# Transposing DMAs in place of TensorE transposes: attention weights, finished rows and edge counts of a four-layer graph network

## The chip, the cores and the metric

One core of one Trainium2 chip runs the whole program. The metric is the device time of one execution in microseconds (us). The engines are TensorE (PE, matmuls; PEld is its loading of the stationary operand), VectorE (DVE), ScalarE (ACT), GpSimd (POOL) and SyncE (SP, which here only issues DMAs and waits). Each engine runs its own instruction stream in order, and semaphores order the streams against each other.

## What is computed

A graph of N = 1250 nodes with 768 features and 21250 edges passes four residual layers, each followed by a layer norm. The first layer is a softmax aggregation with a two-layer perceptron. The other three are pairs of graph attentions. One attention, cut to what matters, is:

```
h = (x @ W).reshape(N, heads, d_out)
e = leaky_relu(as_n[src] + ad_n[dst], 0.2)
ex = exp(e - segment_max(e, dst)[dst])
out = segment_sum(ex[:, :, None] * h[src], dst) / segment_sum(ex, dst)
```

The kernel computes it densely. The edges become a 1280 x 1280 matrix of counts (T = 10 blocks of 128 nodes, padded), its logarithm is added to the logits, and `segment_sum` becomes a matmul of the exponentials with `h`.

## The kernel before

**A unit** is one head and one block of 128 destination nodes. Its steps are those of the class `Attention`: `upper` (DVE, L880) builds 128 x 1280 logits in `room_logit`, `greatest` (DVE, L890) adds the log counts from `room_logc` (640 KB, loaded by SP for each unit at L938) and finds the row's peak, and `exps` (ACT, L824) takes the exponentials in place. The sums need the source nodes on the partitions, so `turn` (PE, L767) transposes the ten 128 x 128 f32 blocks into PSUM. `highs` (ACT, L840) copies them out of PSUM as f16, `low` (DVE, L899) writes the f16 remainder, and `sums` (PE, L790 to L792) multiplies: for each block hi x hi, hi x lo, lo x hi. `finish` (DVE, L924) scales the sum into a row. `logit`, `pt_hi` and `pt_lo` have two buffers each.

**Five stages use f16 pairs or f32.** `t1a` (four heads of 512 columns, 40 units), `t1b` (one head of 768, 10 units) and `t3b` (one head of 768, 10 units) use the f16 pairs. `t2a`, `t2b` and `t3a` keep f32 weights.

**The four-headed stage** is `wide_attention_then_gat_in`. In its step `s` PE runs, in this order: `att.turn(s + 1)`, `att.sums(s)` (30 matmuls of 512 columns), `turn_row(s - 1)` (L1975, four f32 transposes of the finished row `y`), and `products(s - 2)` (L1992 to L1994, 24 matmuls that project the row with the next layer's weights). ACT writes the high half of the turned row (L2019), DVE the low half (L2068). DVE also applies the ELU (L2080, L2082), adds the projected row to `acc` (L2101), and for the last head computes two scores and a low half more (L2116, L2124). Next-layer weights are split in steps 0 and 1 of each head (L2141).

**The single-headed stages** are `normed_attention_then_gat_in` (`t1b`; each unit also has layer-norm work and, for the first six, the preparation of a weight block on DVE, L1090 and L1094; later units also project rows on PE, L1195 and following) and `last_attention` (`t3b`; per step DVE runs `chain`, `bias_row`, `upper`, `greatest`, `low`, `close`, in this order). In the `t1b` stage SP also loads `x` and the next weights.

**The edge counts** are built in `aggregate`: per block of 128 nodes PE runs `count` (L370, L377, one-hot matmuls fed by DVE), then `products` of the block before (L402, 60 matmuls), then `turn` (L389, ten f16 transposes of `count_h`), which ACT copies to `count_t` in `keep` (L447).

Every one of these orders is written out by hand. No planner moves anything.

Of the kernel before, what the change touches and what calls it, by code (L numbers as in the profile page):

```python
# [13 lines left out]
P = 128  # L14
BANK = 512
# [7 lines left out]
def bass_gnn_kernel(nc: bass.Bass, ins, out: bass.AP):  # L23
# [10 lines left out]
    with root:  # L34
# [43 lines left out]
        def aggregate(x, rows, last_peak, count_t, hi, lo, tcol, shift, bands, low_peak, inv_peak, neg_peak, t_d):  # L78
# [12 lines left out]
            with ExitStack() as ctx:  # L91
# [5 lines left out]
                ident_h = sb(ctx, "ident_h", [P, P], F16)  # L97
# [40 lines left out]
                copied, turned, count_in = sem("g_copied"), sem("g_turned"), sem("g_count_in")  # L138
                summed, saved, logged_den = sem("g_summed"), sem("g_saved"), sem("g_logged_den")
                guessed, chain, banded = sem("g_guessed"), sem("g_chain"), sem("g_banded")  # L140
                N_CONST = 17
                TABLE = 16 + 2 * G
                PEAK = 10
                turned_ps = ps[:, 6 * BANK:6 * BANK + NP // 2].bitcast(F16)

                with nc.Block() as block:
                    @block.gpsimd
                    def _(pool):
# [23 lines left out]
                        pool.wait_ge(consts, 16)  # L172
                        pool.tensor_copy(ident_h[:], ident[:]).then_inc(consts, 1)
# [5 lines left out]
                    def _(sp):  # L179
# [14 lines left out]
                        for i in range(T):  # L194
                            sp.wait_ge(masked, i + 1)
# [148 lines left out]
                    def _(pe):  # L344
# [39 lines left out]
                        def turn(b):  # L384
                            pe.wait_ge(copied, b + 1)
                            if b:
                                pe.wait_ge(count_in, b)
                            for k in range(T):
                                mm = pe.transpose(turned_ps[:, k * P:(k + 1) * P], count_h[:, k * P:(k + 1) * P],  # L389
                                                  ident_h[:])  # L390
                            mm.then_inc(turned, 1)

                        def products(i):
                            pe.wait_ge(count_in, i + 1)
# [17 lines left out]
                        turn(0)  # L412
                        for b in range(1, T):
# [4 lines left out]
                            turn(b)  # L418
# [3 lines left out]
                    def _(act):  # L422
# [3 lines left out]
                        def take(b):  # L426
                            of = ps[:, 0:NP]
                            act.wait_ge(block_done, b + 1)
                            if b:
                                act.wait_ge(turned, b)  # L430
# [13 lines left out]

                        def keep(b):
                            act.wait_ge(turned, b + 1)
                            act.activation(count_t[:, b].rearrange("p k s -> p (k s)"), turned_ps,  # L447
                                           ACT.Copy).then_inc(count_in, 1)
# [34 lines left out]
                        keep(0)  # L483
# [9 lines left out]
                        for b in range(1, T):  # L493
                            take(b)
                            save(b - 1)
                            keep(b)
                            invert(b - 1)
# [166 lines left out]
        EARLY = GROUPS[-1][0]  # L664

# [13 lines left out]
        class Attention:  # L679


            def __init__(self, room, name, H, C, scores, logc_rows, bias_d, loops=True, ring=3, fifths=2, row_buffers=2,
                         after=None):
# [30 lines left out]
                self.inverted = sem(f"{name}_inverted")  # L714
# [2264 lines left out]
```

## Time and profile before

| what | us |
|---|---|
| median of three runs | 2476.51 (2470.5 to 2479.34) |
| the profiled execution | 2475.72 |
| its span, first to last instruction | 2473.8 |
| PE busy | 2317.6 (94%) |
| DVE busy | 1641.8 (66%) |
| ACT busy | 1002.8 (41%) |

The profiled execution lies 0.8 us under the median. A busy PE means that a matmul was in flight. Matmuls overlap, so the time that a piece of PE's work takes is the distance between the starts of two matmuls and not the sum of their durations.

### The profile page before, as it was taken

The numbers are of one execution on the slowest core, as the hardware profiler recorded it, in microseconds if no ns is written. First come the engines' busy times: TensorE is split into PE (matmuls) and PEld (weight loads), VectorE is DVE, ScalarE is ACT, GpSimd is POOL, SyncE is SP. The second block draws the span as 40 slices with busy tenths as digits, with TensorE's granted clock in tenths as the row PEclk, the third lists the DMA queues.
The fourth block names the chain that finished last, engine by engine and source line by source line (L and its number), as shares of the span: only waits on it lengthen the run. The fifth ranks groups of instructions, "written<-read, shape, count | busy, mean of one in ns | idle before, by whom it ended". The sixth has DMA issues, their size and how long they took to land. (4 is left out here: it accounts for less than half of the span.)

```text
span 2473.8 us, 37706 instructions
## 1 busy us (share of the span) xinstructions
PE 2317.6 (94%) x14588; PEld 1543.6 (62%) x14588; DVE 1641.8 (66%) x3248; ACT 1002.8 (41%) x1823; POOL 43.7 (2%) x92
## 2 busy tenths in 40 slices
PE   5799989999989999999898999988999899999998
PEld 2344446654445555555555689978665699997655
DVE  7877555335457777778797587656443579995387
ACT  2533362222124333333332266556321467774231
POOL 0000000000000000000000000000000000000000
PEclk8999999999999999999999999998999999999999
DMA  2111152111012222121141055334000256661021
GB/s 88 45 45 67 45 180 95 35 61 47 10 59 92 92 86 101 54 101 43 50 183 40 1 204 178 118 104 168 33 33 1 100 207 226 230 211 59 33 101 44
DMA packets 59925, 226.82 MB, mean 92 GB/s; under 512 B 7319, under 2 KB 9883, under 8 KB 59626
## 3 DMA queue, kind: packets, MB, share of 16 engines
q1 hardware_dynamic: 55258, 204.06, 23.7%
q0 software_dynamic: 4496, 20.40, 2.6%
q8 instruction: 116, 1.90, 0.3%
q14 instruction: 55, 0.45, 0.1%
HBM read 202.72 MB, written 21.72 MB: 91 GB/s over the span
## 5 line engine op out<-in xcount | busy, mean ns | idle before, releaser
L824 ACT ACTIVATE room_logit<-room_logit,room_peak 128x1280 f32<-128x1280 f32 x200 | 272.6, 1363 | 273.2 <-DVE room_peak L890 271.7
L767 PE MATMUL ps<-ident,room_logit 128*128 128x128 f32 x2000 | 268.2, 283 | 46.8 <-ACT room_logit L824 26.7
L890 DVE CUSTOM_DVE_ANT_0 room_logit<-room_logit,room_logc 128x1280 f32<-128x1280 f32 x186 | 276.2, 1485 | 13.4 <-PEq L54 3.4
L767 PEld LDWEIGHTS ps<-ident,room_logit 128*128 128x128 f32 x2000 | 231.0, 145 | 67.9 <-ACT room_logit L824 42.2
L880 DVE SCALAR_TENSOR_TENSOR room_logit<-room_s_row,room_d_most,room_s_row_fifth 128x1280 f32<-128x1280 f32 x134 | 207.0, 1545 | 10.3 <-PE ps L767 6.8
L788 PE MATMUL ps<-feat,t3a_pt_hi 128*128 128x128 f32 x1600 | 193.5, 276 | 0.1
L788 PEld LDWEIGHTS ps<-feat,t3a_pt_hi 128*128 128x128 f32 x1600 | 186.9, 193 | 0.5 <-issue 0.3
L790 PE MATMUL ps<-slots,t1a_pt_hi 128*128 128x512 f16 x400 | 152.4, 381 | 0.0
L791 PE MATMUL ps<-slots,t1a_pt_hi 128*128 128x512 f16 x400 | 152.2, 380 | 0.0
L792 PE MATMUL ps<-slots,t1a_pt_lo 128*128 128x512 f16 x400 | 152.1, 380 | 0.0
L788 PE MATMUL ps<-feat,t2a_pt_hi 128*128 128x192 f32 x800 | 137.4, 327 | 0.0
L840 ACT ACTIVATE t3a_pt_hi<-ps 128x512 f32<-128x512 f32 (+1 forms) x240 | 109.1, 526 | 60.5 <-PE ps L767 60.4
L788 PEld LDWEIGHTS ps<-feat,t2a_pt_hi 128*128 128x128 f32 x800 | 129.7, 191 | 0.0
L377 PE MATMUL ps<-hot_src,hot_dst 128*128 128x512 f16 (+1 forms) x504 | 102.9, 357 | 0.0
L840 ACT ACTIVATE t1a_pt_hi<-ps 128x512 f16<-128x512 f32 (+1 forms) x120 | 54.5, 525 | 111.2 <-PE ps L767 111.1
L402 PE MATMUL ps<-sm_hi,count_t 128*128 128x512 f16 x300 | 81.8, 382 | 16.4 <-DVE sm_lo L284 14.3
L264 DVE TENSOR_SCALAR hot_src<-iota,edge_cols 128x1280 f16<-128x1280 f16 x168 | 91.8, 547 | 0.0
L899 DVE TENSOR_TENSOR t1a_pt_lo<-ps,t1a_pt_hi 128x512 f16<-128x512 f32 (+1 forms) x120 | 64.9, 595 | 28.4 <-ACT t1a_pt_hi L840 28.4
L402 PE MATMUL ps<-sm_lo,count_t 128*128 128x512 f16 x300 | 81.7, 382 | 0.0
L377 PEld LDWEIGHTS ps<-hot_src,hot_dst 128*128 128x128 f16 x504 | 45.0, 101 | 57.0 <-DVE hot_src L264 21.3
L1814 DVE SCALAR_TENSOR_TENSOR slots<-ps,slots 128x512 f16<-128x512 f32 x40 | 27.6, 691 | 77.5 <-ACT slots L1711 77.5
L1622 PE MATMUL ps<-slots 128*128 128x512 f16 (+1 forms) x240 | 78.2, 326 | 0.0
(383 smaller groups left out, 4981.1 us busy)
## 6 DMA issues: line engine op xcount, KB each, us to landing
room_logc<-logc_d SPq DMA_DIRECT2D x98, 640.0 KB, 3.9
room_logc<-bare_d SPq DMA_DIRECT2D x88, 640.0 KB, 4.0
slots<-in_L_gnn_W_dram SPq DMA_DIRECT2D x42, 256.0 KB, 3.0
room_s_row<-src_rows_d SPq DMA_DIRECT2D x14, 640.0 KB, 5.2
bare_d<-logs SPq DMA_DIRECT2D x10, 640.0 KB, 2.9
logc_d<-logs SPq DMA_DIRECT2D x10, 640.0 KB, 4.2
t2a_logc<-logc_d SPq DMA_DIRECT2D x10, 640.0 KB, 3.8
slots<-in_L_gnn_W_dram SPq DMA_DIRECT2D x12, 384.0 KB, 3.7
```

The costliest lines, as they stand in the source:

```text
L264: v.tensor_scalar(hot_src[:, k], iota[:], edge_cols[:, bass.ds(t + (k + G * P), 1)], None, ALU.is_equal).then_inc(hot_ready, 1)
L377: mm = pe.matmul(ps[:, a:z], hot_dst[:, k], hot_src[:, k, a:z], start=False, stop=False, skip_group_check=True)
L402: mm = pe.matmul(ps[:, OUT0 * BANK + a:OUT0 * BANK + z], count_t[:, i, k], half[:, k, a:z], start=(k == 0 and h == 0), stop=(k == T - 1 an ...
L767: mm = pe.transpose(ps[:, k * P:(k + 1) * P], self.logit[:, u % 2, k * P:(k + 1) * P], ident[:])
L788: mm = pe.matmul(into, self.pt_hi[:, r, k], self.part_hi(k, h, a, z), start=first, stop=last)
L790: pe.matmul(into, self.pt_hi[:, r, k], self.part_hi(k, h, a, z), start=first, stop=False)
L791: pe.matmul(into, self.pt_hi[:, r, k], self.part_lo(k, h, a, z), start=False, stop=False)
L792: mm = pe.matmul(into, self.pt_lo[:, r, k], self.part_hi(k, h, a, z), start=False, stop=last)
L824: act.activation(self.logit[:, u % 2], self.logit[:, u % 2], ACT.Exp, bias=self.peak[:, u % 2:u % 2 + 1], scale=-1.0, accum_out=self.denom ...
L840: act.activation(self.pt_hi[:, u % 2, ka:kz].rearrange("p k n -> p (k n)"), ps[:, ka * P:kz * P], ACT.Copy).then_inc(self.high, 1)
L880: v.scalar_tensor_tensor(out=self.logit[:, u % 2], in0=self.s_row[:, r], scalar=self.d_most[:, h, i:i + 1], in1=self.fifth_rows[h % self.f ...
L890: v.tensor_tensor_reduce(self.logit[:, u % 2], self.logit[:, u % 2], self.logc[slot], -1.0, -NO_EDGE / 10, ALU.add, ALU.min, self.peak[:, ...
```

## The change

`Attention` gets a flag `crossed`, set for `t1a`, `t1b` and `t3b`. For their units from the second on, `highs` and `low` work on the untransposed exponentials: one ACT copy of 128 x 1280 to `p_hi` (f16), and one DVE subtraction to `p_lo`, both from SBUF. A new function `cross` on SP turns each with one transposing DMA of 320 KB into `pt_hi` and `pt_lo`. `turn` issues nothing for those units. `p_hi` and `p_lo` have one buffer each.

```diff
+            def cross(self, sp, u):
+                if u == 0 or u >= self.U:
+                    return
+                if u >= 2:
+                    sp.wait_ge(self.summed, self.NC * (u - 1))
+                sp.wait_ge(self.high, NG + u)
+                sp.dma_start_transpose(out=self.pt_hi[:, u % 2], in_=self.p_hi[:]).then_inc(self.hi_in, 16)
+                sp.wait_ge(self.split, NG + u)
+                sp.dma_start_transpose(out=self.pt_lo[:, u % 2], in_=self.p_lo[:]).then_inc(self.lo_in, 16)
...
             def turn(self, pe, u):
-                if u >= self.U:
+                if u >= self.U or self.crossed and u:
                     return
...
-                        if c == 0:
+                        if c == 0 and not (self.crossed and u):
                             pe.wait_ge(self.taken, NG * u + g + 1)
+                        elif c == 0 and g == 0:
+                            pe.wait_ge(self.hi_in, 16 * u)
+                            pe.wait_ge(self.lo_in, 16 * u)
...
+                if self.crossed and u:
+                    act.wait_ge(self.expd, u + 1)
+                    if u > 1:
+                        act.wait_ge(self.split, NG + u - 1)
+                        act.wait_ge(self.hi_in, 16 * (u - 1))
+                    act.activation(self.p_hi[:], self.logit[:, u % 2], ACT.Copy).then_inc(self.high, 1)
+                    return
...
+                if self.crossed and u:
+                    v.wait_ge(self.high, NG + u)
+                    if u > 1:
+                        v.wait_ge(self.lo_in, 16 * (u - 1))
+                    v.tensor_tensor(self.p_lo[:], self.logit[:, u % 2], self.p_hi[:], ALU.subtract
+                                    ).then_inc(self.split, 1)
+                    return
```

In the four-headed stage the finished row goes the same way: `take_row` (ACT) and `split` (DVE) write `y_hi` and `y_lo` in SBUF, and SP turns each with a DMA of 128 KB.

```diff
-                        for u in range(U):
-                            att.load_unit(sp, u)
+                        def cross_row(n):
+                            if n < 0:
+                                return
+                            if n >= 2:
+                                sp.wait_ge(summed, NO * (n - 1))
+                            sp.wait_ge(high, n + 1)
+                            sp.dma_start_transpose(out=xt_hi[:, n % 2], in_=y_hi[:]).then_inc(xt_hi_in, 16)
+                            sp.wait_ge(low, n + 1)
+                            sp.dma_start_transpose(out=xt_lo[:, n % 2], in_=y_lo[:]).then_inc(xt_lo_in, 16)
+
+                        for u in range(U + 2):
+                            if u < U:
+                                att.load_unit(sp, u)
+                                att.cross(sp, u)
+                            cross_row(u - 2)
```

In `aggregate` the PE transposes (`turn`) and the ACT copy (`keep`) go, and SP issues one transposing DMA per block before it stores the block's logarithms:

```diff
                         for i in range(T):
+                            sp.wait_ge(copied, i + 1)
+                            sp.dma_start_transpose(out=count_t[:, i], in_=count_h[:]).then_inc(count_in, 16)
                             sp.wait_ge(masked, i + 1)
                             sp.dma_start(bare_d[:, i], logs[:, 0:NP]).then_inc(rows_stored, 16)
```

In the `t1b` stage the loads of `x` and of the next weights move from SP's queue to POOL's. The logit steps of all attentions work on 1250 columns where they worked on 1280, and the pads of `room_logit` are set to zero once.

SP's queue in the middle of a head of the four-headed stage, before (`room_logc` is the load of a unit's log counts, `room_s_row` and its `fifth` the load of the next head's scores):

```order
L938 DMA room_logc<-logc_d 128x1280 x10
L942 DMA room_s_row<-src_rows_d 128x1280
L944 DMA room_s_row_fifth<-src_rows_d 128x1280
L938 DMA room_logc<-logc_d 128x1280 x10
```

and the same queue now (`p_hi`, `p_lo` are a unit's weights, `y_hi`, `y_lo` the finished row of two units before):

```order
L950 DMA room_logc<-logc_d 128x1280
L994 DMA_TRANSPOSE t1a_pt_hi<-t1a_p_hi 128x10x128
L996 DMA_TRANSPOSE t1a_pt_lo<-t1a_p_lo 128x10x128
L1978 DMA_TRANSPOSE g_xt_hi<-g_y_hi 128x4x128
L1980 DMA_TRANSPOSE g_xt_lo<-g_y_lo 128x4x128
L950 DMA room_logc<-logc_d 128x1280
L994 DMA_TRANSPOSE t1a_pt_hi<-t1a_p_hi 128x10x128
L996 DMA_TRANSPOSE t1a_pt_lo<-t1a_p_lo 128x10x128
```

A unit had one transfer in this queue, and has five.

PE in the same stage, from the last sums of a unit to the projection of an earlier row, before:

```order
L790 MATMUL ps<-slots,t1a_pt_hi 128x512
L791 MATMUL ps<-slots,t1a_pt_hi 128x512
L792 MATMUL ps<-slots,t1a_pt_lo 128x512
L1975 MATMUL ps<-ident,g_y 128x128 x4
L1992 MATMUL ps<-slots,g_xt_hi 128x512
L1993 MATMUL ps<-slots,g_xt_hi 128x512
```

and now:

```order
L787 MATMUL ps<-slots,t1a_pt_hi 128x512
L788 MATMUL ps<-slots,t1a_pt_hi 128x512
L789 MATMUL ps<-slots,t1a_pt_lo 128x512
L2022 MATMUL ps<-slots,g_xt_hi 128x512
L2023 MATMUL ps<-slots,g_xt_hi 128x512
```

The four transposes of the row are gone, and so are the ten that stood ahead of a unit's sums.

DVE in the last stage, `t3b`, from the bias of a row to the low half of the weights, before:

```order
L880 SCALAR_TENSOR_TENSOR room_logit<-room_s_row,room_d_most,room_s_row_fifth 128x1280
L890 ISA room_logit,room_peak<-room_logit,room_logc 128x1280
L890 ISA room_peak 128x1
L899 TENSOR_TENSOR t3b_pt_lo<-ps,t3b_pt_hi 128x512 x2
L899 TENSOR_TENSOR t3b_pt_lo<-ps,t3b_pt_hi 128x256
```

and now:

```order
L884 SCALAR_TENSOR_TENSOR room_logit<-room_s_row,room_d_most,room_s_row_fifth 128x1250
L895 ISA room_logit,room_peak<-room_logit,room_logc 128x1250
L895 ISA room_peak 128x1
L906 TENSOR_TENSOR t3b_p_lo<-room_logit,t3b_p_hi 128x1280
```

The place of the low half in DVE's order is the same, and a DMA now follows it before PE can start.

## Rows read from the trace of the kernel before

**Rows 1.** The page: busy time and share of the span
```profile
PE 2317.6 (94%) x14588; PEld 1543.6 (62%) x14588; DVE 1641.8 (66%) x3248; ACT 1002.8 (41%) x1823; POOL 43.7 (2%) x92
```

**Rows 2.** Windows: length, then busy (count) per engine, clock, DMA share, GB/s
```profile
745.00:1210.00 465.00, 464.08 (x2628) 264.95 (x2628) 347.56 (x552) 168.12 (x292) 7.50 (x14) 1.00 0.23 77
...
899.00:910.90 11.90, 11.90 (x70) 6.83 (x69) 8.23 (x14) 3.93 (x7) 0.00 (x0) 1.00 0.17 55
...
1152.40:1164.30 11.90, 11.90 (x70) 6.85 (x69) 10.77 (x19) 4.78 (x8) 0.00 (x0) 1.00 0.01 4
1257.20:1269.40 12.20, 10.83 (x70) 6.71 (x68) 11.78 (x39) 3.84 (x8) 0.00 (x0) 1.00 0.33 120
2392.80:2403.60 10.80, 10.80 (x72) 6.92 (x71) 9.46 (x22) 3.18 (x8) 0.00 (x0) 1.00 0.41 125
```

**Rows 3.** Timeline, four-headed stage, PE: start, duration, line
```profile
901.10 0.60 PE L1975 MATMUL ps<-ident,g_y 128*128 128x128 f32 x4
901.54 0.38 PE L1992 MATMUL ps<-slots,g_xt_hi 128*128 128x512 f16 x1
...
905.44 1.25 PE L767 MATMUL ps<-ident,room_logit 128*128 128x128 f32 x10
906.53 0.38 PE L790 MATMUL ps<-slots,t1a_pt_hi 128*128 128x512 f16 x1
```

**Rows 4.** Timeline, four-headed stage, DVE
```profile
906.76 1.62 DVE L899 TENSOR_TENSOR t1a_pt_lo<-ps,t1a_pt_hi 128x512 f16<-128x512 f32 x3 [0.70 <-ACT t1a_pt_hi L840]
908.30 1.54 DVE L880 SCALAR_TENSOR_TENSOR room_logit<-room_s_row,room_d_most,room_s_row_fifth 128x1280 f32<-128x1280 f32 x1
```

**Rows 5.** Timeline, edge stage, PE: transposes of one block's counts
```profile
167.86 0.72 PE L389 MATMUL ps<-ident_h,count_h 128*128 128x128 f16 x10
168.42 1.25 PE L370 MATMUL ps<-lead_src,lead_dst 128*128 128x512 f16 x6
...
178.66 0.22 PE L380 MATMUL ps<-iota,zeros 128*128 128x128 f16 x1
```

**Rows 6.** Timeline, stage t1b, PE: a unit's transposes, with the idle time ahead
```profile
1258.83 1.31 PE L767 MATMUL ps<-ident,room_logit 128*128 128x128 f32 x10 [1.37 <-ACT room_logit L824]
```

**Rows 7.** Timeline, last stage t3b, PE
```profile
2402.58 1.25 PE L767 MATMUL ps<-ident,room_logit 128*128 128x128 f32 x10
2403.67 0.38 PE L790 MATMUL ps<-out,t3b_pt_hi 128*128 128x512 f16 x1
```

**Rows 8.** Timeline, last stage t3b, DVE
```profile
2402.78 0.48 DVE L924 SCALAR_TENSOR_TENSOR x<-ps,t3b_inv,x 128x256 f32<-128x256 f32 x1 [0.88 <-PE ps L792]
...
2408.71 1.62 DVE L899 TENSOR_TENSOR t3b_pt_lo<-ps,t3b_pt_hi 128x512 f16<-128x512 f32 x3
2410.24 0.15 DVE L1331 TENSOR_TENSOR n_tmp<-n_root 128x2 f32<-128x2 f32 x1
```

**Rows 9.** DMA issues of the page: KB each, median us from issue to landing
```profile
room_logc<-logc_d SPq DMA_DIRECT2D x98, 640.0 KB, 3.9
logc_d<-logs SPq DMA_DIRECT2D x10, 64.0 KB, 1.5
```

**Rows 10.** DMA queue in 2376 to 2386 us: packets, MB, share of 16 engines
```profile
q1 hardware_dynamic: 144, 0.66, 19.4%
```

**Rows 11.** The same in 0 to 9 us, where nearly all packets are small
```profile
DMA packets 663, 0.28 MB, mean 32 GB/s; under 512 B 244, under 2 KB 636, under 8 KB 663
...
q1 hardware_dynamic: 663, 0.28, 21.2%
```

**Rows 12.** DVE groups: mean ns of one wide subtraction or minimum from SBUF
```profile
L269 DVE TENSOR_TENSOR logs<-logs,mask 128x1408 f32<-128x1408 f32 x10 | 16.2, 1624 | 18.1 <-ACT logs L443 18.1
```

**Rows 13.** Timeline, ACT, four-headed stage: one exponential per unit
```profile
899.62 1.36 ACT L824 ACTIVATE room_logit<-room_logit,room_peak 128x1280 f32<-128x1280 f32 x1 [4.03 <-DVE room_peak L890]
...
911.52 1.36 ACT L824 ACTIVATE room_logit<-room_logit,room_peak 128x1280 f32<-128x1280 f32 x1 [4.03 <-DVE room_peak L890]
```

More of the change, by code:

```diff
@@ L382, in count @@
                             mm.then_inc(block_done, 1)
[L384 to L391, printed above, removed]
                         def products(i):
-                            pe.wait_ge(count_in, i + 1)
+                            pe.wait_ge(count_in, 16 * (i + 1))
                             if i:
@@ L664, in bass_gnn_kernel @@
         EARLY = GROUPS[-1][0]
+        NODES = [(a, min(z, N)) for a, z in CHUNKS]
         class Room:
@@ L729, in enter @@
                 self.taken = self.split if part_lo else self.high
+                if self.crossed:
+                    self.p_hi = sb(ctx, f"{name}_p_hi", [P, NP], F16)
+                    self.p_lo = sb(ctx, f"{name}_p_lo", [P, NP], F16)
                 if self.scaled_rows:
@@ L736, in acc, with logit_free @@
                 return bank(b, z - a)
+            def logit_free(self, u):
+                return (self.split, NG + u) if self.crossed and u else (self.turned, NG * (u + 1))
             def row_at(self, h):
@@ L747, in spread @@
                 if g == 0 and self.after:
-                    pe.wait_ge(self.after.taken, NG * self.after.U)
+                    if self.after.crossed:
+                        pe.wait_ge(self.after.split, NG)
+                    else:
+                        pe.wait_ge(self.after.taken, NG * self.after.U)
                 for k in range(ka, kz):
@@ L823, in exps @@
                 act.wait_ge(self.logit_done, u + 1)
[L824 removed]
+                act.activation(self.logit[:, u % 2, 0:N], self.logit[:, u % 2, 0:N], ACT.Exp, bias=self.peak[:, u % 2:u % 2 + 1],
                                scale=-1.0, accum_out=self.denom[:, u:u + 1]).then_inc(self.expd, 1)
@@ L854, in first_upper @@
                     if self.after:
-                        v.wait_ge(self.after.turned, NG * (self.after.U - 1))
+                        v.wait_ge(*self.after.logit_free(self.after.U - 2))
                 v.wait_ge(self.fifth_up, c + 1)
@@ L1877, in tile_scores @@
             return lambda i: s[:, bass.ds(i, 1)].rearrange("p o e h -> p (o e) h")
-        t1a = Attention(room, "t1a", H1, C1, scores1, logc_d, ins["L1_gnn_b1"], row_buffers=1)
-        t1b = Attention(room, "t1b", 1, D, scores2, logc_d, ins["L1_gnn_b2"], ring=4, after=t1a)
+        t1a = Attention(room, "t1a", H1, C1, scores1, logc_d, ins["L1_gnn_b1"], row_buffers=1, crossed=True)
+        t1b = Attention(room, "t1b", 1, D, scores2, logc_d, ins["L1_gnn_b2"], ring=4, after=t1a, crossed=True)
         def wide_attention_then_gat_in(att, nxt):
@@ L2225, in _ @@
                             pool.dma_start(rows[:, k], over_partitions(ins[f"L2_gnn_{key}"])).then_inc(rows_in, 16)
+                        for u in range(2, max(T, lin.KT)):
+                            row_and_weights(u)
                     @block.tensor
@@ L2722, in bass_gnn_kernel @@
         f_hi, f_lo = feat5[:, :, 0:D], feat5[:, :, D:2 * D]
-        t3b = Attention(room, "t3b", 1, D, sc5, bare_d, ins["L3_gnn_b2"], loops=False, ring=4, after=t3a)
+        t3b = Attention(room, "t3b", 1, D, sc5, bare_d, ins["L3_gnn_b2"], loops=False, ring=4, after=t3a, crossed=True)
         def gat_then_gat_in_turned(att, nxt):
@@ L2887, in _ @@
                             att.load_unit(sp, u)
+                            att.cross(sp, u)
                         for i in range(T):
```

101 lines of the change are left out of this document (44 added, 57 removed).

## The prediction

> **What bounds the kernel now.** I read the shares first: PE is busy in 94% of the span and DVE in 66% [rows 1]. Then the windows, since a share over the whole span hides the stages. In the four-headed stage (745 to 1210 us, 40 units) PE is busy for 464 of 465 us [rows 2]. One of its units, from one exponential to the next, takes 11.90 us [rows 13], with PE busy all of it, DVE 8.23 and ACT 3.93 [rows 2]. So this stage is PE's alone, and what is taken off PE comes off the time as long as nothing else reaches 11.9. For its last ten units DVE is at 10.77 of 11.90 [rows 2]: close behind. In stage t1b a unit takes 12.20 us with DVE busy for 11.78, PE for 10.83 [rows 2]: DVE sets the pace, and PE waits for the exponential before its transposes (1.37 us) [rows 6]. In the last stage PE is busy for all of a unit and DVE for 9.46 of 10.80 [rows 2]. In the edge stage PE goes from the products into the transposes and on into the next count without a gap [rows 5].
>
> **What leaves PE.** The ten transposes of a unit end where the sums begin: 906.53 - 905.44 = 1.09 us. The four of a finished row take 901.54 - 901.10 = 0.44 us [rows 3]. In the last stage it is again 1.09 us [rows 7], and in the edge stage 168.42 - 167.86 = 0.56 us for a block [rows 5].
>
> **What it costs to turn by DMA** no row of this trace shows, so it is bounded. A unit of the four-headed stage moves 2 x 320 + 2 x 128 = 896 KB, the work of 2.8 transfers of 320 KB, beside its 640 KB of log counts. Lower bound: it moves bytes like the load of the log counts. That load kept 16 engines busy for 19.4% of 10 us, 1.94 us [rows 10], and landed after 3.9 us [rows 9], so about 2.0 us is fixed. For 320 KB this gives 1.0 us of engine time and 3.0 us from issue to landing. Upper bound: it moves in pieces no longer than a turned row, 128 elements of f16 or 256 bytes, and each costs what a small packet costs. In the first 9 us 663 packets of 0.42 KB on average took 21.2% of 16 x 9 us, 46 ns each [rows 11]. 320 KB are 1280 such pieces, 80 for each engine: 3.7 us of engine time, 5.7 us to landing. I take 4 us to landing and 2 us of engine time, between the two and nearer to the lower end: the 46 ns come from loads out of DRAM that start and stop, and these transfers stay within SBUF and follow on one another.
> The page "DMA: Bandwidth & Descriptors" of the Trainium skill, section "Latency and other measured facts", gives 261 GB/s for one kernel's transposing DMA: 1.3 us for 320 KB. With it the landing would come at 3.3 us and the sum below would end near 2409.
>
> **Four-headed stage.** Without transposes a unit's PE work is 11.90 - 1.09 - 0.44 = 10.37 us. Does the DMA fit? Engines: 2.8 x 2 + 1.9 = 7.5 of 10.37 us. Latency: DVE's low half of the next unit starts right after the last addition of a step, at the step's start on PE (906.76 against 906.53) [rows 3, 4]. It was held there by ACT's copy out of PSUM (0.70 us) [rows 4]. It no longer is, since the copy needs no transpose. It is one operation from SBUF: 1.62 us for 1408 columns [rows 12] makes about 1.48 for 1280, against 1.54 now [rows 4]. So the low half stands some 2 us into the step and is wanted at 10.37: 8 us for 4. The row's halves have more room, since they are wanted only behind the sums of the step after. SP does the waiting: `cross` waits for high, for split and for the sums two units back, and behind it stand the row's two DMAs and the next log counts. The latter are loaded three units ahead, so a late issue costs nothing. The single buffers `p_hi` and `p_lo` must have landed one step later, which 4 us allow. So steps 4 to 29 (26 units) gain 1.53 us: 40 us. In the last ten DVE becomes the bound: 10.77 - 0.06 (low half) - 0.07 (30 columns fewer in two steps of 1.5 us) is 10.64, with a little slack 10.7, a gain of 1.2: 11 us, as the tenth ends in the tail. The first four steps have no row or wait for DVE: 3 us. At the end the last row must be turned with PE drained: 4 us to landing where a transpose took 0.44, of which two projections still to run hide most: -1. Sum **53 us**. Clock 1.00 throughout [rows 2], and nothing gives PE a reason to fall idle.
>
> **Edges.** The count of a block is turned while PE builds the next one, 178.66 - 168.42 = 10.2 us [rows 5], so the landing is hidden. SP waits behind it for the masked logarithms, which come later anyway. 9 blocks x 0.56 = **5 us**. The first transposes stand in the start-up, where PE waits for DVE, and are worth nothing.
>
> **Stage t1b.** Five units bound by DVE gain only what DVE loses, 0.06 + 0.07 and a bit: 0.2 x 5 = 1. For four later units PE has projections too, and I take 1.09 for three of them: 3. Sum **4 us**. The loads of `x` now go through POOL's queue. They are issued several units ahead, so I put them at nothing. Were they late, the first bias addition would wait for a few us.
>
> **Last stage.** Here the DMA's latency is on a chain. Let E be the end of a unit's sums. DVE waits for it (0.88 us) [rows 8], finishes the row, and only then builds the logits and the low half, which is done at 2410.24, 7.6 us after E = 2402.6 [rows 7, 8], 7.4 with the shorter steps. That low half belongs to the unit after next. PE meanwhile sums the next unit, 10.84 - 1.09 = 9.75 us. So two units take at least 9.75 + 7.4 + L, with L the landing time, one unit half of that. With L = 4 it is 10.6 against 10.84: 0.2 x 8 = **2 us**. The point where it turns is L = 4.5. At L = 3 the period is 10.1, at 5.7 it is 11.4.
>
> **Sum**: 53 + 5 + 4 + 2 = 64 us. The profiled execution took 2475.7 (span 2473.8), 0.8 under the median, so the forecast is 2476.5 - 64 = **2413 us**.
>
> **The rivals.**
> *A dearer transfer that still pays.* At 3.2 us of engine time for 320 KB a unit of the wide stage needs 2.8 x 3.2 + 1.9 = 10.9 us of all DMA engines, and the stage gains 1.0 x 37. With L = 5.2 the last stage loses 0.3 x 8. The result is 2476.5 - 37 - 5 - 2 + 3 = 2435, with anything from 2425 to 2468 around it. For it speaks the width of the bounds. The same would come from SP if issuing one transfer took 3.5 us there.
> *The DMA engines (or SP's queue) become the bound: slower.* At the upper bound the unit needs 224 pieces x 46 ns + 1.9 = 12.2 us against 11.90: +0.35 x 38 = 13. The last stage goes to 11.4, +5. The edges give back 5. The result is 2489. The point from which it decides is (11.9 - 1.94) / 2.8 = 3.56 us of engine or issue time for each 320 KB. Against it: DMA engines are only 17% busy in such a unit now [rows 2], and the pieces may cost much less than 46 ns.
> *Block by block: much slower.* If each 128 x 128 block were a transfer of its own, one after another at the 1.5 us of a 64 KB store [rows 9], a wide unit would need 28 x 1.5 = 42 us: +30 x 39, and with 18 us for each of 18 units in the other stages about 3970 us. Nothing in the trace speaks for it but that nothing excludes it.
> The page "VectorE: DVE Perf Modes" of the Trainium skill, section "The three transpose paths", speaks this way: 1309 ns for a 128 x 128 block by DMA against 390 ns by TensorE. Taken ten times over, it would make 13 us of each 320 KB.
> *No change.* Wide stage at 11.8: the engine time falls within 0.1 us of 3.5, or gains there and losses at the end cancel.
>
> **How the numbers follow.** Forecast 0.62, the dearer transfer 0.20, no change 0.04, engines or queue bound 0.10, block by block 0.04. Faster than 0.3% (about what a measurement of this kernel tells from no change): 0.62 + 0.20 = 0.82. Same 0.04, slower 0.14. The range: at the lower bound of the DMA's price the wide stage gains 1.53 in nearly all units (58), the edges 5, t1b 8 and the last stage 8, which gives 2397. I take 2396. Upwards it takes in the dearer transfer and no change, up to 2476, and leaves out the 0.14 of the slow cases and a few hundredths below.
>
> **What would show it.** Wide stage: the distance of two exponentials 10.4 us (steps 4 to 29), 10.7 in the last head, no gap before the first matmul of the sums. A gap there with a DMA as releaser means that latency or engine time decides. DMA share in such a unit around 0.6 to 0.7; above 0.95 the rival holds. Last stage: a gap before the sums of 0.8 us on average, with the low half's DMA as its releaser, landing 4 us after issue. t1b: a distance of 12.0 and DVE without idle time. I am wrong if a 320 KB transposing DMA takes over 3.5 us of the engines or of SP.

## The result: a smaller gain than forecast

| what | before | after |
|---|---|---|
| median | 2474.7 us | 2448.5 us (2447.75 to 2451.97) |
| ratio, 95% interval | | 0.9896 (0.9875 to 0.9918) |
| span of the profiled execution | 2473.8 | 2450.2 |
| mean granted clock over the span | | 0.965 |

The kernel became faster by 26 us; the forecast was 64. The first question is in which stage the rest is missing. The table takes each stage from its first sums on PE to the first sums of the next one.

| from the first sums of | before | after | gained | forecast |
|---|---|---|---|---|
| (start up to `t1a`, with the edge stage) | 745.4 | 738.7 | 6.7 | 5 |
| `t1a` (four heads) | 489.2 | 465.7 | 23.5 | 53 |
| `t1b` | 198.8 | 210.8 | -12.0 | 4 |
| `t2a` to `t3a`, nothing turned by DMA | 925.8 | 922.8 | 3.0 | 0 |
| `t3b` to the end of the span | 114.6 | 112.2 | 2.4 | 2 |

Two rows carry the miss: `t1a` gave less than half, and `t1b` lost. Together they are some 46 us short, and the other rows gave 5 more than forecast. The stages `t2a` to `t3a` have only shorter logit steps, and the prediction put them at nothing. `t3a` took 407.4 us before and 401.4 to 404.9 in the twelve traces since, so a part of the 3 us is probably real. It was not tried by itself.

The page's shares after, for the row of before in [rows 1]:

```profile
PE 2248.4 (92%) x13758; PEld 1456.3 (59%) x13758; DVE 1616.3 (66%) x3135; ACT 978.8 (40%) x1699; POOL 51.7 (2%) x107
```

PE's busy time fell by 69 us, but its share of the span fell too: waiting has come in. The windows of after show where (length, then busy time and count for PE, PEld, DVE, ACT and POOL, granted clock, DMA share, GB/s). The DMA share adds up the whole time of every packet that starts in the window, over 16 engines, so it can pass 1:

```profile
805.42:815.80 10.38, 10.38 (x56) 5.29 (x54) 7.87 (x12) 3.74 (x6) 0.00 (x0) 1.00 0.68 152
838.00:849.00 11.00, 4.97 (x30) 2.69 (x29) 6.26 (x11) 4.78 (x7) 1.06 (x2) 0.88 1.13 218
1269.00:1280.00 11.00, 1.03 (x10) 0.68 (x7) 10.36 (x34) 3.73 (x6) 0.00 (x0) 0.69 1.17 165
```

The first is a steady unit of `t1a`, and it is just what was forecast: 10.38 us, PE busy all of it, the DMA engines at 0.68 (compare the 11.90 at 0.17 in [rows 2]). The second lies behind a change of head: PE busy for 5 of 11 us, the DMA share above 1. The third lies in `t1b`: PE all but idle. The waits of after name the transfers (engine, line, what it waited for: us in total, times, longest):

```profile
PE ps L787 <- DMA t1a_pt_lo<-t1a_p_lo: 23.7, 7, 7.7
PE ps L787 <- DMA t1b_pt_lo<-t1b_p_lo: 17.4, 2, 10.3
PE ps L787 <- DMA t3b_pt_lo<-t3b_p_lo: 5.1, 4, 1.7
```

**The change of head.** The exponentials of `t1a` on ACT, one for each unit, show the rhythm and where it breaks:

```profile
805.42 1.34 ACT L821 ACTIVATE room_logit<-room_logit,room_peak 128x1250 f32<-128x1250 f32 x1 [6.10 <-DVE room_peak L895]
815.80 1.34 ACT L821 ACTIVATE room_logit<-room_logit,room_peak 128x1250 f32<-128x1250 f32 x1 [6.10 <-DVE room_peak L895]
831.75 1.34 ACT L821 ACTIVATE room_logit<-room_logit,room_peak 128x1250 f32<-128x1250 f32 x1 [11.68 <-DVE room_peak L895]
```

One unit takes 15.95 us in place of 10.38, and the next ones 9.15, 12.62 and 13.04 before the rhythm is back. The four together are 9.2 us late, and the three changes of head cost about 30 us (9.2, 11.7 and 8.9). Where DVE stood, and what SP issued meanwhile:

```profile
812.63 1.51 DVE L884 SCALAR_TENSOR_TENSOR room_logit<-room_s_row,room_d_most,room_s_row_fifth 128x1250 f32<-128x1250 f32 x1
...
828.59 1.52 DVE L884 SCALAR_TENSOR_TENSOR room_logit<-room_s_row,room_d_most,room_s_row_fifth 128x1250 f32<-128x1250 f32 x1 [5.50 <-issue]
```

```profile
812.75 2.45 SPq L996 DMA_TRANSPOSE t1a_pt_lo<-t1a_p_lo  x1
817.82 1.19 SPq L1978 DMA_TRANSPOSE g_xt_hi<-g_y_hi  x1
819.05 1.26 SPq L1980 DMA_TRANSPOSE g_xt_lo<-g_y_lo  x1
820.36 0.58 SPq L950 DMA_DIRECT2D room_logc<-logc_d  x1
820.98 0.43 SPq L954 DMA_DIRECT2D room_s_row<-src_rows_d  x1
821.46 0.43 SPq L956 DMA_DIRECT2D room_s_row_fifth<-src_rows_d  x1
821.99 3.28 SPq L994 DMA_TRANSPOSE t1a_pt_hi<-t1a_p_hi  x1
825.30 3.53 SPq L996 DMA_TRANSPOSE t1a_pt_lo<-t1a_p_lo  x1
```

There is one buffer for the score row of a head. It is free at 814.14, when DVE's L884 has built the last logits of the old head, and SP is free at 815.20. DVE wants the new row at 823.09, 5.50 us before it gets it. But next in SP's program stand the finished row's two transposes, the first of which waits for ACT's `y_hi` until 817.82. The row loads go out at 820.98 and 821.46, 5.8 us after SP was free (6.8 and 4.9 us at the other two changes of head), and land 5.5 and 7.1 us after issue: at 828.6, which is when DVE goes on.

**Stage `t1b`.** Its loads moved from SP to POOL's queue, and nothing spaces them there. POOL issued ten within 5 us at the stage's start, and five more (a block of weights and four rows of `x`) within 3 us later:

```profile
1265.38 0.54 POOL L1083 DMA_DIRECT2D l2a_w_in<-in_L_gnn_W_dram  x1 [10.94 <-DVE l2a_w_lo L1116]
1265.91 2.12 POOL L2246 DMA_DIRECT2D x<-x_spill  x4
```

In the same stretch, the low half on SP, the DMA issues (KB each, median us to landing) in a window from 1266, and PE:

```profile
1266.52 1.55 SPq L996 DMA_TRANSPOSE t1b_pt_lo<-t1b_p_lo  x1
```

```profile
x<-x_spill POOLq DMA_DIRECT2D x4, 384.0 KB, 8.4
t1b_pt_lo<-t1b_p_lo SPq DMA_TRANSPOSE x1, 13.6
```

```profile
1280.30 0.58 PE L787 MATMUL ps<-acc,t1b_pt_hi 128*128 128x512 f16 x1 [10.27 <-DMA t1b_pt_lo<-t1b_p_lo]
```

A transfer that lands in 4.5 us in `t1a` takes 13.6 here beside four rows of `x`, and PE stands idle for 10.27 us. The same happens at the start (7.14 us of idle PE at 1223.36).

### The profile page after: what moved, and what is told of

Read it like the earlier page. It is cut to its first block and busy times, and to the rows that moved or that the text cites. A ratio compares the mean times of both kernels' runs of the same rounds, so it can differ in the third digit from the quotient of the medians.

```text
span 2450.2 us, 36096 instructions
## 1 busy us (share of the span) xinstructions
PE 2248.4 (92%) x13758; PEld 1456.3 (59%) x13758; DVE 1616.3 (66%) x3135; ACT 978.8 (40%) x1699; POOL 51.7 (2%) x107
## 2 busy tenths in 40 slices
DMA packets 265105, 277.88 MB, mean 113 GB/s; under 512 B 213527, under 2 KB 216091, under 8 KB 264810
## 5 line engine op out<-in xcount | busy, mean ns | idle before, releaser
L821 ACT ACTIVATE room_logit<-room_logit,room_peak 128x1250 f32<-128x1250 f32 x200 | 268.4, 1342 | 347.9 <-DVE room_peak L895 346.8
L895 DVE CUSTOM_DVE_ANT_0 room_logit<-room_logit,room_logc 128x1250 f32<-128x1250 f32 x186 | 270.6, 1455 | 12.7 <-PEq L54 3.5
L761 PE MATMUL ps<-ident,room_logit 128*128 128x128 f32 x1430 | 192.3, 284 | 39.7 <-ACT room_logit L821 21.5
L884 DVE SCALAR_TENSOR_TENSOR room_logit<-room_s_row,room_d_most,room_s_row_fifth 128x1250 f32<-128x1250 f32 x134 | 203.2, 1517 | 29.2 <-issue 18.8
L761 PEld LDWEIGHTS ps<-ident,room_logit 128*128 128x128 f32 x1430 | 163.9, 145 | 55.4 <-ACT room_logit L821 26.2
L787 PE MATMUL ps<-slots,t1a_pt_hi 128*128 128x512 f16 x400 | 156.7, 392 | 25.7 <-DMA t1a_pt_lo<-t1a_p_lo 23.7
L788 PE MATMUL ps<-slots,t1a_pt_hi 128*128 128x512 f16 x400 | 156.2, 390 | 0.0
L787 PE MATMUL ps<-acc,t1b_pt_hi 128*128 128x512 f16 (+1 forms) x200 | 68.5, 343 | 20.8 <-DMA t1b_pt_lo<-t1b_p_lo 17.4
L787 PEld LDWEIGHTS ps<-slots,t1a_pt_hi 128*128 128x128 f16 x400 | 40.0, 100 | 74.1 <-issue 33.3
L2022 PE MATMUL ps<-slots,g_xt_hi 128*128 128x512 f16 (+1 forms) x240 | 78.2, 326 | 1.5 <-issue 1.4
L1644 PE MATMUL ps<-slots 128*128 128x512 f16 (+1 forms) x240 | 78.2, 326 | 0.0
L1646 PE MATMUL ps<-slots 128*128 128x512 f16 (+1 forms) x240 | 78.2, 326 | 0.0
```

The lines of the kernel that those rows point to most:

```text
L761: mm = pe.transpose(ps[:, k * P:(k + 1) * P], self.logit[:, u % 2, k * P:(k + 1) * P], ident[:])
L787: pe.matmul(into, self.pt_hi[:, r, k], self.part_hi(k, h, a, z), start=first, stop=False)
L788: pe.matmul(into, self.pt_hi[:, r, k], self.part_lo(k, h, a, z), start=False, stop=False)
L821: act.activation(self.logit[:, u % 2, 0:N], self.logit[:, u % 2, 0:N], ACT.Exp, bias=self.peak[:, u % 2:u % 2 + 1], scale=-1.0, accum_out= ...
L884: v.scalar_tensor_tensor(out=self.logit[:, u % 2, 0:N], in0=self.s_row[:, r, 0:N], scalar=self.d_most[:, h, i:i + 1], in1=self.fifth_rows[ ...
L895: v.tensor_tensor_reduce(self.logit[:, u % 2, 0:N], self.logit[:, u % 2, 0:N], self.logc[slot][:, 0:N], -1.0, -2 * NO_EDGE if self.loops e ...
```

## Experiments

All runs stand against the kernel before, whose median over the runs shared with them was 2473.6 to 2474.0 us. "After" is 2448.5.

### The score row ahead of the finished row's transposes

```diff
                                 att.cross(sp, u)
+                                att.load_next_row(sp, u + 1)
                             cross_row(u - 2)
```

`load_next_row` is the row load taken out of `load_unit`, where it then no longer stands.

> The changed kernel with one wait and two loads moved on SP: the load of the next head's score rows (2 x 640 KB) is issued before the finished row's transposes and no longer behind them. Theory Q (the load is late because SP waits for ACT's y_hi in front of it): VectorE's 5.5 us of idle time ahead of the first logits of a head goes, three times; some of it comes back as contention, so 2449 becomes about 2437. Rival C (the DMA engines are full at a head's change, the order of issue does not matter): within 3 us of 2449, the idle time stays.

Measured: 2422.2 us (2419.5 to 2425.5), ratio 0.9795 (0.9779 to 0.9812). That is 26 us less than after, and more than was expected of it. SP and DVE at the same change of head:

```profile
816.01 0.58 SPq L954 DMA_DIRECT2D room_s_row<-src_rows_d  x1
...
818.52 1.19 SPq L1983 DMA_TRANSPOSE g_xt_hi<-g_y_hi  x1
```

```profile
822.32 1.48 DVE L906 TENSOR_TENSOR t1a_p_lo<-room_logit,t1a_p_hi 128x1280 f16<-128x1280 f32 x1
823.72 1.52 DVE L884 SCALAR_TENSOR_TENSOR room_logit<-room_s_row,room_d_most,room_s_row_fifth 128x1250 f32<-128x1250 f32 x1
```

DVE goes on without a gap, and the exponentials run through the change of head at 10.37 to 10.38 us. The stage takes 435.7 us: a gain of 53.5 over before, where 53 was forecast. So 30 us by the traces' stages, 26 by the medians, of the missing 38 hang on the place of two issues in SP's program. The stall of DVE itself was 5.5, 7.1 and 6.2 us; the rest of the 10 us of a head was its wake. Five of the seven waits of PE for `t1a_pt_lo` in after stand there, 21.1 of 23.7 us, and with the row loads in time they are gone. What made a late stall into late transfers was not tried by itself; the DMA share above 1 in the second window at the top suggests that row loads, weight loads and transposes met on the engines.

### The same, with POOL's weight loads at the head change cut down

```diff
-                                pool.dma_start(raw(m), w_d[m * P:(m + 1) * P, :]).then_inc(loads(m)[0], 16)
+                                pool.dma_start(raw(m)[:, 0:16], w_d[m * P:(m + 1) * P, 0:16]).then_inc(loads(m)[0], 16)
```

> As e1_row_early, and the twelve loads of the next heads' weights by POOL's queue in the four-headed stage carry 16 of 768 columns, so that most of these weights are not loaded (the output is not the reference's; all waits and all splitting work stay). Theory C (bulk loads from POOL's queue at a head's change make a transposing DMA land after 10.5 us where it takes 4.4): the waits of PE for the low halves in steps 1 to 3 of a head go, about 3 x 3 us under e1_row_early, near 2428. Rival V (VectorE's splitting of the weights in these steps decides): the same as e1_row_early.

Only 16 of 768 columns of the next head's weights are loaded. Measured: 2424.3 us (2420.6 to 2425.0), ratio 0.9794 (0.9778 to 0.9811), the same as with the full loads. With the score row in time, POOL's loads cost nothing. Whether they made the wake in after longer was not tried by themselves.

### `t1b` turned by PE again

```diff
-        t1b = Attention(room, "t1b", ..., ring=4, after=t1a, crossed=True)
+        t1b = Attention(room, "t1b", ..., ring=4, after=t1a)
```

> The changed kernel with stage t1b turned by TensorE again (not crossed); its loads of x and weights stay on POOL's queue. Theory (transposing DMAs that meet the bulk loads of this stage cost 12 us where before they cost nothing): the stage returns to its 167 us between first sums and the next stage's first sums, total about 2437. Rival (the move of the loads to POOL's queue is what costs): the stage stays near 178 us, total 2447 or more.

Measured: 2435.3 us (2432.6 to 2435.9), ratio 0.9841 (0.9825 to 0.9858), and `t1b` takes 198.5 us, as before (198.8). POOL's loads stay as bunched as in after. So the move of the loads alone costs nothing; it is the transposing DMAs that cannot bear them.

### `t1b` turned by DMA, with its loads back on SP

```diff
                     def _(sp):
+                        sp.wait_ge(x_away, 16 * T)
+                        row_and_weights(0)
+                        row_and_weights(1)
                         att.load_more(sp)
                         for u in range(T):
                             att.load_unit(sp, u)
                             att.cross(sp, u)
+                            if u:
+                                row_and_weights(u + 1)
```

The same loads go from POOL's program.

> The changed kernel with the loads of x and of the next weights in stage t1b back on SP's queue, behind the unit's two transposing DMAs. Theory M (small pieces of a transposing DMA crawl when they share the engines with a second queue's bulk packets): the wait of 10.3 us ahead of the sums of unit 5 goes, total about 2438; the wait of 7.1 us at the stage's start stays, since bias and score rows still come by POOL. Rival S (it is the amount of bytes, not the second queue): the wait stays in some unit, total within 3 us of 2449.

Measured: 2439.7 us (2431.0 to 2442.8), ratio 0.985 (0.9827 to 0.9872). `t1b` takes 202.8 us, against 210.8 in after and 198.8 before, and PE still waits there:

```profile
PE ps L787 <- DMA t1b_pt_lo<-t1b_p_lo: 13.8, 4, 7.6
```

The queue alone spaces the later loads, not the ones at the start.

### The two mends together

> e1's edit (the next head's score row on SP ahead of the finished rows' transposing DMAs) and e2's (the last wide stage, t1b, turned by PE again, its loads on POOL) together. Theory: the two causes are apart in time and add. e1 stood at 2422 us, with t1b taking 210 us from its first sums to those of t2a where PE's turning took 199: 2422 - 12 = 2410, and t1b 198 to 199 us long. Rival: e1 shortens the stage ahead, so t1b's loads start at another point of POOL's queue and e2's gain there is partly had already: 2416 to 2422.

The edits of the first and the third experiment. Measured: 2409.5 us (2408.5 to 2411.8), ratio 0.9737 (0.9721 to 0.9754), `t1b` 199.1 us. The two causes add up as computed. The gain over before is 64 us, as much as the forecast sum, but that agreement is partly luck: `t1b` gives nothing of it, and 3 us of it stand in `t2a` to `t3a`.

### `t1b` turned by DMA, with POOL's loads spaced

```diff
                         row_and_weights(0)
-                        row_and_weights(1)
                         att.pool_rows(pool)
                         lin.pool_att(pool, ...)
+                        row_and_weights(1)
+                        pool.wait_ge(att.lo_in, 16)
...
                         for u in range(2, max(T, lin.KT)):
+                            pool.wait_ge(att.lo_in, 16 * (u - 1))
                             row_and_weights(u)
```

The first experiment's edit is in this run too.

> e1's edit, t1b still crossed, but POOL's loads spread over t1b's units: row 0 of x, the first weights, the bias and the two score rows at the start, each later pair only when an earlier lo half has landed (so neither ten loads at once at the start, nor four rows of x at once later). Theory: t1b's loss is the transposing DMAs sharing the engines with bursts; without bursts the two stalls of PE there (19.0 us in e1) shrink to under 6 and t1b takes 190 to 198 us, 2403 to 2411 in all. Rival: crossing loses in this stage by itself (a longer path through SP and the DMA for each unit): t1b stays at 205 us or more, 2417 or more.

Measured: 2411.1 us (2407.8 to 2414.1), ratio 0.9748 (0.9729 to 0.9767). The wait of PE is down from 19.0 us to

```profile
PE ps L787 <- DMA t1b_pt_lo<-t1b_p_lo: 4.0, 1, 4.0
```

and `t1b` takes 198.6 us. So the transposing DMAs lose in this stage only beside the bursts, and the bursts cost nothing without them. It also shows that crossing this stage (having its units turned by DMA) is worth nothing even when it is hardly disturbed: 198.6 against 198.8 before and 199.1 with the two mends. The windows of its last four units, and below them the same units turned by PE (the run of the two mends):

```profile
1225.10:1237.10 12.00, 11.21 (x72) 6.67 (x70) 11.58 (x35) 3.73 (x7) 1.07 (x2) 1.00 0.66 177
1237.10:1251.67 14.57, 12.05 (x64) 6.70 (x64) 14.12 (x38) 3.73 (x6) 0.81 (x2) 0.88 0.32 72
1251.67:1269.74 18.07, 15.11 (x84) 8.88 (x85) 15.45 (x42) 3.75 (x8) 0.56 (x2) 0.81 0.26 59
1269.74:1284.36 14.62, 13.32 (x76) 7.13 (x74) 12.04 (x23) 4.57 (x11) 0.24 (x1) 1.00 0.37 73
```

```profile
1224.21:1236.37 12.16, 10.87 (x70) 6.82 (x69) 11.74 (x37) 3.82 (x9) 2.64 (x5) 1.00 0.47 156
1236.37:1251.07 14.70, 11.88 (x78) 7.48 (x75) 14.24 (x40) 3.81 (x9) 0.00 (x0) 1.00 0.13 51
1251.07:1269.26 18.19, 15.34 (x97) 10.93 (x98) 15.57 (x44) 3.83 (x10) 0.00 (x0) 0.91 0.00 1
1269.26:1283.99 14.73, 12.85 (x73) 7.07 (x72) 12.16 (x25) 4.66 (x12) 0.00 (x0) 1.00 0.14 45
```

Each unit is shorter by 0.11 to 0.16 us, which is what DVE saves. None gives back the 1.09 us that PE saves: PE was not busy for all of them before either. What little is gained goes again into the first units, where the landing comes into the chain.

### The finished rows of `t1a` turned by PE

```diff
-                            cross_row(u - 2)
...
                                 att.sums(pe, s)
+                            turn_row(s - 1)
```

With `turn_row`, ACT's and DVE's halves out of PSUM and the waits as before the change; the weights stay with the DMA.

> The finished rows of the four-headed stage turned by PE as before the change, everything else as after it. SP then issues no transposing DMA of rows, so nothing stands ahead of the next head's score row and the three stalls at head changes go, as in e1. Theory: beside e1 (2422) each of 40 rows costs PE its 0.44 us again: unit pitch 10.81 in place of 10.37 and 2422 + 17.6 = 2440. Rival 1: PE has room in this stage and the pitch stays at 10.37: 2422 to 2426. Rival 2: the bank that the turned rows stand in makes ACT, DVE and PE wait for each other as before, more than the 0.44: pitch over 11.1, 2452 or more.

Measured: 2438.9 us (2435.3 to 2443.6), ratio 0.9862 (0.9841 to 0.9883). The exponentials of two steady units:

```profile
871.61 1.34 ACT L821 ACTIVATE room_logit<-room_logit,room_peak 128x1250 f32<-128x1250 f32 x1 [6.37 <-DVE room_peak L895]
882.42 1.34 ACT L821 ACTIVATE room_logit<-room_logit,room_peak 128x1250 f32<-128x1250 f32 x1 [6.46 <-DVE room_peak L895]
```

10.81 us, as computed from 10.37 + 0.44. Beside the 2422.2 with the row load early, crossing the rows is worth 16.7 us. In after it cost 26 (by the medians) at the head changes, so this part of the change lost by itself: with it undone the kernel is 9.6 us faster than after.

### The last stage turned by PE

```diff
-        t3b = Attention(room, "t3b", ..., ring=4, after=t3a, crossed=True)
+        t3b = Attention(room, "t3b", ..., ring=4, after=t3a)
```

The first experiment's edit is in this run too.

> e1's edit, and the last stage (t3b) turned by PE as before the change. Theory: after, t3b from its first sums to the end took 112.2 us, before 114.6, so crossing is worth 2.4 us there: 2424.5 in all, t3b 114 to 115 us long. Rival: the gain came from elsewhere (the clock, the stage's start) and t3b stays at 112 to 113: 2422.

Measured: 2424.8 us (2421.2 to 2429.7), ratio 0.9802 (0.9781 to 0.9823). The medians cannot tell this from 2422.2. In the traces the stage takes 116.2 us against 112.7, so 3.5 us for crossing it. With before (114.6) there are two traces of the stage turned by PE, and the eleven turned by DMA lie between 112.0 and 114.0, so crossing it is worth some 2 to 4 us.

### The edge counts turned by PE

The edge stage as before the change, all else as with the two mends.

> The edge stage's counts turned by PE as before the change, all else as in e5 (2409.5 us). Theory: nine blocks get their 0.56 us back on PE, 5 us, and with the copy out of PSUM that ACT no longer makes the stage gained 6.7 by the traces (first sums of the four-headed stage at 745.4 before, 738.7 after): they stand at 745 again, 2415 to 2417 in all. Rival: the gain ahead of the four-headed stage came from elsewhere; they stay at 739 to 740, 2410.

Measured: 2413.8 us (2411.1 to 2414.6), ratio 0.9757 (0.9741 to 0.9773): 4.3 us more, near the 5 forecast and under the 6 to 7 that the first comparison of traces had suggested. The first sums of `t1a` stand at 741.8 against 739.8, which is only 2.0 us, and in the other traces with the counts turned by DMA they stand between 736.8 and 740.2. So the edges' gain is 2 to 4 us by these runs, and they do not show it closer.

### One and two transposing DMAs more in each unit

Both runs stand on the two mends. The DMAs turn features into a buffer that nobody reads.

```diff
                 sp.dma_start_transpose(out=self.pt_lo[:, u % 2], in_=self.p_lo[:]).then_inc(self.lo_in, 16)
+                for j, to in enumerate(self.spare):
+                    if u > 1:
+                        sp.wait_ge(self.spare_in[j], 16 * (u - 1))
+                    sp.dma_start_transpose(out=to[:], in_=self.spare_src).then_inc(self.spare_in[j], 16)
```

> e5, and in the four-headed stage one more transposing DMA of 320 KB in each unit from unit one on, behind the two of the weights, out of features that lie still into a buffer nobody reads; nothing but SP's next issue waits for it. It asks what such a DMA costs the engines. A unit of 10.37 us holds 2.8 of them and 1.9 us of log counts. If one costs 1.9 us, as the windows' share of 0.67 says, the sum is 9.1 us and the pitch stays 10.37: 2410. If that share understates it and one costs over 2.3 us, the pitch is 1.9 + 3.8 x that, at 2.5 us 11.4: 2450. Third reading: the share doesn't count, but the path does (SP's issue and the landing of the hi half behind the extra one): single stalls, 2412 to 2425.

> The same with two more in each unit: 4.8 of 320 KB beside 1.9 us of log counts. At 1.9 us each the sum is 11.0 us, above 10.37: +0.65 x 38 = 25, 2434. At 1.3 us each (261 GB/s) it is 8.1 and nothing changes, 2410, unless SP's issues (two of 1.2 and four of 1.4 to 2.3 us, 10 us in all with the log counts) fill SP's time first. At 2.5 us each it is 13.9: +135, 2545.

With one more: 2408.3 us (2407.0 to 2411.8), ratio 0.9743 (0.9727 to 0.9759), no change against 2409.5. With two: 2471.2 us (2464.7 to 2477.2), ratio 0.9986 (0.9973 to 0.9999), 62 us more, where the share of the windows had promised 25. Windows over the same 130 us of `t1a`, with none, one and two more, each from its own trace:

```profile
870.00:1000.00 130.00, 129.92 (x680) 66.33 (x679) 102.05 (x143) 50.68 (x68) 2.13 (x4) 1.00 0.79 171
```

```profile
870.00:1000.00 130.00, 130.00 (x682) 66.43 (x679) 102.89 (x142) 49.26 (x65) 2.14 (x4) 1.00 0.98 205
```

```profile
870.00:1000.00 130.00, 113.27 (x557) 54.84 (x556) 86.94 (x120) 43.43 (x57) 3.21 (x6) 0.96 1.02 208
```

and with two more PE, ACT and DVE all wait for these transfers:

```profile
PE ps L789 <- DMA t1a_pt_lo<-t1a_p_lo: 44.4, 25, 9.3
ACT t1a_p_hi L840 <- DMA t1a_pt_hi<-t1a_p_hi: 36.4, 27, 2.9
DVE t1a_p_lo L908 <- DMA t1a_pt_lo<-t1a_p_lo: 26.4, 6, 7.7
```

The stage takes 497.0 us against 435.9. But the 61 us are not spread over its units, as the exponentials of the run with two more show:

```profile
931.29 1.34 ACT L823 ACTIVATE room_logit<-room_logit,room_peak 128x1250 f32<-128x1250 f32 x1 [4.65 <-DVE room_peak L897]
942.58 1.34 ACT L823 ACTIVATE room_logit<-room_logit,room_peak 128x1250 f32<-128x1250 f32 x1 [4.61 <-DVE room_peak L897]
```

Away from the changes of head a unit takes 10.4 to 11.5 us (12.2 once). About 51 of the 61 us lie in the four to six units behind each change of head (the first ones take 16.6, 17.7 and 17.7 us), and there the stall of after is back. The spare DMAs stand in SP's program ahead of the next score row's loads, which go out at 825.07, 949.66 and 1071.84, some 9 us after their buffer is free, and DVE waits 5.9, 6.7 and 6.2 us for them:

```profile
DVE room_logit L886 <- DMA room_s_row_fifth<-src_rows_d: 12.9, 2, 6.7
```

So the 62 us are not the price of the engines alone. The settled units give that price: from 908.62 to 942.23 SP issues three units' DMAs almost without a gap, 11.20 us for each. If the engines are what fills such a unit, a transfer of 320 KB costs (11.20 - 1.94) / 4.8 = 1.93 us; the run with one more bounds it from above at (10.37 - 1.94) / 3.8 = 2.22. That is near the 1.9 us behind the sum of 11.0 us that was expected. Whether the engines or SP's queue fill first these runs don't separate: both are full, and SP's issues stretch to several us as well when the engines are behind.

## Why the prediction missed by more than half

**What held.** PE bounds the wide stage, and 10.37 us is the unit without transposes: measured 10.37 to 10.38, with no gap before the sums, and 10.77 in the last head, where 10.7 was forecast (window of after):

```profile
1150.77:1161.54 10.77, 10.77 (x60) 5.63 (x59) 10.40 (x17) 4.58 (x6) 0.00 (x0) 1.00 0.44 87
```

The price of a transfer was taken at 2.0 us of engine time, between bounds of 1.0 and 3.7; it is about 1.9 by the settled units with two more. The landing was taken at 4 us. The DMA issues of after (median us from issue to landing) say 5.3 for the high half and 4.5 for the low one in `t1a`:

```profile
t1a_pt_hi<-t1a_p_hi SPq DMA_TRANSPOSE x39, 5.3
t1a_pt_lo<-t1a_p_lo SPq DMA_TRANSPOSE x39, 4.5
```

Both are later than 4, and the 8 us between the low half and its use still hid them: the steady units have no gap. In `t3b` the chain of waits of after has this piece (start, us):

```profile
2347.72 3.39 DMA t3b_pt_lo<-t3b_p_lo
```

There PE waits before every second unit's sums (5.1 us in 4 waits), and two units take 11.06 + 9.76 us, so 10.41 for one, where 10.6 was forecast with a landing of 4 us. So neither the dearer transfer (3.2 us), nor the full engines (from 3.56 us), nor block by block (13 us for each transfer) came true. The edges (5 forecast, 4.3 by undoing them, 2.0 by the traces) and the last stage (2 forecast, 2.4 by the stages, 3.5 by undoing it) held within what these runs can tell.

**The step that failed first** is the account of SP in the four-headed stage: "`cross` waits for high, for split and for the sums two units back, and behind it stand the row's two DMAs and the next log counts. The latter are loaded three units ahead, so a late issue costs nothing." The list of what stands behind was not complete. At each change of head the two loads of the next score row stand in the same queue, behind `cross_row`'s wait for `y_hi`, and they are not loaded ahead: their single buffer is free at 814.14, and DVE wants the new row 9 us later, at 823.09, while the loads take 5.5 and 7.1 us to land. They went out 5 to 7 us late three times. With their wake this cost 30 us; moved ahead, the stage gave 53.5 of the forecast 53. The diff showed `load_unit` and `cross_row` in one loop, and `load_unit` of the last unit of a head issues the row load. The words on the order of log counts held for those alone.

**The second step** is `t1b`, at +4 where -12 was measured. "The loads of `x` now go through POOL's queue. They are issued several units ahead, so I put them at nothing" looked at when the loads arrive, not at what they do to others. They arrived in time, all but the bias. But on SP they had been spaced by the waits of the loop; on POOL ten went out in 5 us and five in 3. The transposing DMAs beside them landed after 8.7 to 13.6 us. With the bursts spaced the loss is gone. The other sentence that failed there is "For four later units PE has projections too, and I take 1.09 for three of them". Such a unit of 14.70 us had PE busy for 11.88, and crossing it gained 0.13. Having more work does not make an engine the bound; the window of that unit would have told.

**The range and the sign** held, 2448.5 within 2396 to 2476. The number lies where the rival of a dearer transfer had put it, by another cause: the transfer was not dearer, it was late at three places and crowded at two.

A transfer of 320 KB took about 1.9 us of the engines, some 172 GB/s. The page "DMA: Bandwidth & Descriptors" of the Trainium skill, section "Latency and other measured facts", reports 261 GB/s for one kernel's transposing DMA, which by our estimate makes 1.3 us of 320 KB. By that price two more in each unit would have left a settled unit at 10.37 us; it took 11.2. Since SP's queue was full there too, this alone does not settle it, but the settled units without extra transfers speak the same way: with a DMA share of 0.70 over four of them (879.02 to 920.52 with the two mends), 2.8 transfers took 0.70 x 10.37 - 1.94 = 5.3 us, 1.9 each. The measurement decides.

The page "VectorE: DVE Perf Modes" of the Trainium skill, section "The three transpose paths", gives 1309 ns for one block by DMA. Here that does not add up over the blocks of one transfer: ten took 1.9 us of the engines and landed after 3.4 to 5.3 us.

## What to carry to other kernels

When a wait is put into a queue, list every issue behind it for every iteration, the rare ones of a loop's last turn too, and ask of each when its buffer comes free and when it is wanted. When loads are moved to a queue without waits, ask whom the burst holds up: a transfer that others wait for within 5 us needs neighbours that are spaced. And taking work off an engine pays in those units alone whose window shows that engine busy throughout.

## What was not expected of the hardware

- In `t1a` of after SP mostly takes 1.19 to 1.26 us to issue a transposing DMA of 128 KB, where a plain load of 640 KB takes 0.32 to 0.58. For one of 320 KB it takes 1.45 us (the median of the high halves, 1.28 the least), and 2.4 for the low half that follows it closely. Two rows and two halves keep SP for some 6 of a unit's 10.38 us. With the engines behind, single issues took 3 to 5.8 us, and all that stands behind them in the queue waits.
- The transfers go in pieces of 256 bytes: packets under 512 bytes rose from 7319 to 213527, and the 14336 packets of 256 bytes between 880 and 920 us of after took 22.5 ns each on average, half of the 46 ns that the prediction's upper bound had taken. By that, too, 320 KB are 80 x 22.5 ns = 1.8 us of each engine.
- The DMA share of a single unit's window says little about what is left: it read 0.67 and 0.87 in two neighbouring units of after with the same 153 GB/s. Over a longer stretch it adds up: 0.79 without extra transfers, and one of 1.9 us in each of 12.5 units makes 0.97, where 0.98 was measured and nothing was lost.
- What a full queue costs depends on what stands in it. With two more in each unit a settled unit lost some 0.8 us, and a change of head 16 to 19 us.
- Where PE idles behind a late transfer, the granted clock falls with it: 0.88 and 0.69 in the two windows of after at the top, 1.00 in the steady unit. The stall costs more than its length. Behind the idle time of 10.27 us the sums of after start 0.43 us apart, in place of the 0.22 of the steady units of `t1a`. That is the lower of the two levels (1.2 and 2.4 GHz):

```profile
1280.68 0.63 PE L788 MATMUL ps<-acc,t1b_pt_hi 128*128 128x512 f16 x1
1281.11 0.63 PE L789 MATMUL ps<-acc,t1b_pt_lo 128*128 128x512 f16 x1
```
